# Attention over edges: four PSUM banks for z, one each for turned weights and sums, and the sum taken out first in each step

### What is the reference?

```python
for k in range(3):
    xl = x @ Wl[k] + bl[k]
    xr = x @ Wr[k] + br[k]
    ef = ea2 @ We[k]
    m = leaky_relu(xl[src2] + xr[dst2] + ef, 0.2)
    logit = m @ att[k]
    alpha = segment_softmax(logit, dst2, n)
    out = segment_sum(xl[src2] * alpha[:, None], dst2, n) + b_out[k]
    ...
```

### What was edited?

z gets four banks (two pairs of two chunks), so TensorE may write z of a pair while that of the pair before is still unread. The turned weights and the weighted sums give up their second bank, so each waits for the reader of the pair just before. On VectorE the accumulate of L1185 moves from behind the logit part to the head of the step.

```diff
--- before.py
+++ after.py
@@ -973,7 +973,7 @@
         "pair_max", "new_max", "shifts", "max_kept", "exp", "exp_turned", "exp_copied", "aggregated", "added", "sum_kept"))
     s_hot = [c.sem(f"{name}_onehots_in{h}") for h in range(2)]
     s_in, s_prep, s_fill = c.sem(f"{name}_rows_in"), c.sem(f"{name}_prep"), c.sem(f"{name}_filled")
-    B_Z, B_M, B_W, B_O = 0, 2, 4, 6
+    B_Z, B_M, B_W, B_O = 0, 4, 6, 7
     L_S, L_MSK, L_MT, L_EXP, L_AGG, L_ACC = 1, 2, 3, 4, 5, 6
     recp = c.recp.rearrange("p (c w) -> p c w", w=PW)
     WeB = c.G[:, 0:2, 0:D]
@@ -1068,8 +1068,8 @@
                         wait(pe, s_hot[(v // 2) % 2], 32 * (r * (UP // 4) + v // 4 + 1))
                     for e in range(2):
                         i = (v % 4) * 2 + e
-                        o, z = c.oT[:, i * P:(i + 1) * P], c.ps[:, B_Z + e, :]
-                        wait(pe, s_s, 2 * (q - 1) + e + 1)
+                        o, z = c.oT[:, i * P:(i + 1) * P], c.ps[:, B_Z + 2 * (v % 2) + e, :]
+                        wait(pe, s_s, 2 * (q - 2) + e + 1)
                         nc.tensor.matmul(z, o, tile_of(c.XRh, t), start=True, stop=False)
                         nc.tensor.matmul(z, o, tile_of(c.XRl, t), start=False, stop=False)
                         nc.tensor.matmul(z, c.eT[:, i * P:(i + 1) * P], c.WeR[:, :], start=False, stop=True).then_inc(s_z, 1)
@@ -1077,18 +1077,18 @@
                 b = v % 2
                 if live(q, NP):
                     wait(pe, s_exp, q + 1)
-                    wait(pe, s_w, q - 1)
+                    wait(pe, s_w, q)
                     for e in range(2):
-                        last = nc.tensor.transpose(c.ps[:, B_W + b, e * P:(e + 1) * P], c.PT[:, b, e * P:(e + 1) * P],
+                        last = nc.tensor.transpose(c.ps[:, B_W, e * P:(e + 1) * P], c.PT[:, b, e * P:(e + 1) * P],
                                                    c.ident[:, :])
                     last.then_inc(s_pT, 1)
                 q, v, _ = back(k, u, L_AGG, UP)
                 b = v % 2
                 if live(q, NP):
                     wait(pe, s_w, q + 1)
-                    wait(pe, s_acc, q - 1)
+                    wait(pe, s_acc, q)
                     for e in range(2):
-                        last = nc.tensor.matmul(c.ps[:, B_O + b, :], c.Wt[:, b, e * P:(e + 1) * P], c.G[:, 2 * v + e, 0:D],
+                        last = nc.tensor.matmul(c.ps[:, B_O, :], c.Wt[:, b, e * P:(e + 1) * P], c.G[:, 2 * v + e, 0:D],
                                                 start=(e == 0), stop=(e == 1))
                     last.then_inc(s_agg, 1)
             tiles = Tiles(nc, pe, c.tiles_p, PAIRS_AT[0], NP, 0, UP)
@@ -1102,7 +1102,7 @@
                 if live(q, NP):
                     wait(act, s_pT, q + 1)
                     wait(act, s_agg, q - 1)
-                    nc.scalar.activation(c.Wt[:, b, :], c.ps[:, B_W + b, 0:2 * P], ACT.Copy).then_inc(s_w, 1)
+                    nc.scalar.activation(c.Wt[:, b, :], c.ps[:, B_W, 0:2 * P], ACT.Copy).then_inc(s_w, 1)
                 q, v, _ = back(k, u, L_EXP, UP)
                 b = v % 2
                 if live(q, NP):
@@ -1136,18 +1136,24 @@
                 q, x, _ = back(k, u, L_ACC, UP)
                 tm, tq = of_max.of(k, u), of_sum.of(k, u)
                 jv, mv, qv = live(j, NP), live(m, NP), live(q, NP)
-                vb, mb, qb = v % 2, w % 2, x % 2
+                vb, mb = v % 2, w % 2
 
                 def add(e):
                     wait(dve, s_z, 2 * j + e + 1)
                     wait(dve, s_dot, 2 * j + e - 1)
                     wait(dve, s_got[2 * v + e], 16 * (r + 1))
-                    nc.vector.tensor_tensor(c.S[:, e, :], c.ps[:, B_Z + e, :], c.G[:, 2 * v + e, 0:D], ALU.add).then_inc(s_s, 1)
+                    nc.vector.tensor_tensor(c.S[:, e, :], c.ps[:, B_Z + 2 * vb + e, :], c.G[:, 2 * v + e, 0:D], ALU.add).then_inc(s_s, 1)
 
                 def dot(e):
                     wait(dve, s_s, 2 * j + e + 1)
                     nc.vector.scalar_tensor_tensor(c.S[:, e, :], c.S[:, e, :], 0.0, c.attB[:, :], ALU.max, ALU.mult,
                                                    accum_out=c.dot[:, 2 * vb + e:2 * vb + e + 1]).then_inc(s_dot, 1)
+                if qv:
+                    den, acc = c.den[:, bass.ds(tq, 1)], tile_of(c.ACC, tq)
+                    wait(dve, s_agg, q + 1)
+                    wait(dve, s_acc, q)
+                    nc.vector.scalar_tensor_tensor(acc, acc, c.scale[:, x % 4:x % 4 + 1], c.ps[:, B_O, :],
+                                                   ALU.mult, ALU.add).then_inc(s_acc, 1)
                 if jv:
                     add(0)
                 if mv:
@@ -1178,12 +1184,6 @@
                     wait(dve, s_lg, j)
                     nc.vector.scalar_tensor_tensor(c.lga[:, :], c.dot[:, 2 * vb:2 * vb + 2], 1.0 - SLOPE, G2,
                                                    ALU.mult, ALU.add).then_inc(s_lga, 1)
-                if qv:
-                    den, acc = c.den[:, bass.ds(tq, 1)], tile_of(c.ACC, tq)
-                    wait(dve, s_agg, q + 1)
-                    wait(dve, s_acc, q)
-                    nc.vector.scalar_tensor_tensor(acc, acc, c.scale[:, x % 4:x % 4 + 1], c.ps[:, B_O + qb, :],
-                                                   ALU.mult, ALU.add).then_inc(s_acc, 1)
                 if jv:
                     wait(dve, s_lga, j + 1)
                     wait(dve, s_msk, j - 1)
```

### Where does the old version spend its time?

The page is one execution under the profiler, slowest core; times in us unless marked ns, Lnnn a source line. Parts: engine busy times, 40 slices in busy tenths (PEclk is TensorE's granted clock), DMA queues, the critical chain, the costliest instruction groups (busy, mean ns, idle before and its releaser), DMA issues. The chain is left out here.

```text
span 6573.8 us, 93342 instructions
## 1 busy us (share of the span) xinstructions
PE 5087.5 (77%) x17000; PEld 2835.8 (43%) x17001; DVE 4732.4 (72%) x12089; ACT 2370.2 (36%) x5161; POOL 2929.1 (45%) x3024
## 2 busy tenths in 40 slices
PE   0018888678887678885788873888867899999989
PEld 0007722334443334442344431222223677777754
DVE  5024577389998789997899986756741688888865
ACT  0014200114443134442144430010011788888854
POOL 4777477014443044440144423746711655555500
PEclk9999999899998899997999986999988999999999
DMA  4023366125553145551255534756732766666620
GB/s 133 28 102 130 123 208 205 59 77 148 143 145 106 42 137 147 144 147 55 79 147 144 144 103 138 209 161 183 209 102 86 154 131 131 131 130 132 130 67 24
DMA packets 334138, 823.25 MB, mean 125 GB/s; under 512 B 60946, under 2 KB 78738, under 8 KB 333796
## 3 DMA queue, kind: packets, MB, share of 16 engines
q0 software_dynamic: 211712, 596.42, 35.1%
q1 hardware_dynamic: 122340, 225.89, 10.4%
HBM read 722.36 MB, written 99.73 MB: 125 GB/s over the span
## 5 line engine op out<-in xcount | busy, mean ns | idle before, releaser
L1048 POOL DMA_INDIRECT G<-table_att,idx x864 | 865.0, 1001 | 1054.2 <-PE ps L1091 897.8
L1091 PE MATMUL ps<-G,Wt 128*128 128x512 f32 x1728 | 849.9, 616 | 1.7 <-DVE ACC L1185 1.7
L878 PE MATMUL ps<-G,hot 128*128 128x512 f32 x1088 | 590.5, 635 | 237.6 <-DMA G<-table,idx 221.1
L815 POOL DMA_INDIRECT G<-table,idx x544 | 514.5, 946 | 403.2 <-ACT idx L803 236.5
L1073 PE MATMUL ps<-XRh,oT 128*128 x864 | 434.7, 503 | 298.3 <-DVE S L1145 216.5
L1145 DVE TENSOR_TENSOR S<-ps,G 128x512 f32<-128x512 f32 x864 | 589.9, 683 | 104.6 <-issue 86.5
L633 PE MATMUL ps<-W,xT 128*128 128x512 f32 x1408 | 640.4, 604 | 27.1 <-DVE MA L1855 26.9
L1149 DVE SCALAR_TENSOR_TENSOR S<-S,attB 128x512 f32<-128x512 f32 x864 | 600.5, 696 | 0.0
L1105 ACT ACTIVATE Wt<-ps 128x256 f32<-128x256 f32 x432 | 165.5, 383 | 1053.3 <-PE ps L1082 1053.1
L895 DVE TENSOR_TENSOR ACC<-ACC,ps 128x512 f32 x544 | 374.3, 688 | 184.2 <-PE ps L878 171.9
L1302 POOL DMA_INDIRECT X<-table_xr,idxr x272 | 434.7, 1598 | 94.0 <-issue 81.0
(11 more groups left out here) (289 smaller groups left out, 11723.1 us busy)
## 6 DMA issues: line engine op xcount, KB each, us to landing
oT<-hots_turned SPq DMA_DIRECT2D x216, 256.0 KB
hots_turned<-hTs SPq DMA_DIRECT2D x72, 256.0 KB
attrs_turned<-eTs SPq DMA_DIRECT2D x68, 256.0 KB, 2.0
eT<-attrs_turned SPq DMA_DIRECT2D x136, 128.0 KB, 2.9
G<-table_att,idx POOLq DMA_INDIRECT x864, 3.6
table_att<-out SPq DMA_DIRECT2D x48, 260.0 KB
by_dst<-pads SPq DMA_DIRECT2D x17, 560.0 KB, 6.9
wide<-by_dst SPq DMA_DIRECT2D x1, 9520.0 KB, 26.3
```

Of the source, the lines that this page charges most:

```text
L815: pool.indirect_dma_start(out=c.G[:, u, 0:width], out_offset=None, in_=table, in_offset=bass.IndirectOffsetOnAxis(ap=c.idx[:, u:u + 1], ax ...
L878: nc.tensor.matmul(c.ps[:, u, :], c.hot[:, u, :], c.G[:, u, 0:D], start=True, stop=True).then_inc(s.used, 1)
L1048: pool.indirect_dma_start(out=c.G[:, v, 0:TW], out_offset=None, in_=table, in_offset=bass.IndirectOffsetOnAxis(ap=c.idx16[:, v:v + 1], axis=0)
L1091: last = nc.tensor.matmul(c.ps[:, B_O + b, :], c.Wt[:, b, e * P:(e + 1) * P], c.G[:, 2 * v + e, 0:D], start=(e == 0), stop=(e == 1))
```

### How long did it take before?

| what | before |
|---|---|
| median of 3 runs | 6581.88 us (6580.55 to 6588.62) |
| the profiled execution: time, span | 6575.53 us, 6573.8 us |
| busy share of the span: PE, DVE, ACT, POOL | 77%, 72%, 36%, 45% |
| L1145 DVE S<-ps,G x864: busy, mean, idle before | 589.9 us, 683 ns, 104.6 us (issue 86.5) |
| L1149 DVE S<-S,attB x864: busy, mean | 600.5 us, 696 ns |
| L1091 PE ps<-G,Wt x1728: busy, mean, idle before | 849.9 us, 616 ns, 1.7 us |
| L1073 PE ps<-XRh,oT x864: busy, mean, idle before | 434.7 us, 503 ns, 298.3 us (DVE S L1145 216.5) |
| one step, small DVE operations: L1179 lga, L1190 lg, L1193 den | 0.16 us, 0.15 us, 0.21 us |
| window 1500 to 1600 us (first attention): PE, DVE busy | 88.62 us, 92.24 us |

### What happened to the run time?

The edit cost 0.85% of the run time.

The change made the kernel slower: 6638.74 us median of 4 runs (6637.47 to 6642.01) against 6581.36 us before (6580.55 to 6588.62). The ratio is 1.0085, with a 95% interval of 1.0068 to 1.0103. The profiled execution has a span of 6636.6 us against 6573.8 us.

A forecast was written before the change was run, and what follows sets the result against it. The prediction took VectorE to set the pace in the attention stages, with TensorE nearly as full. From 6582 us it took 45 us of reduction waits and added 13 us for the new order: 6550 us, range 6515 to 6590.

The forecast's parts named there:

- VectorE sets the pace, and TensorE's slow spells reach it through the turned logits: Attention stages: VectorE runs without gaps, about 4.24 us a step; slower TensorE leaves the reduction idle 58.0 us in 43 cases.
- Four z banks and the sum taken out first give back about 45 us of those waits: Reduction's waits in the attention stages: some 1.0 us given back in each of 43 cases, about 45 us.
- 0.3 us of waiting in each of the 43 cases: Waiting forecast to remain at half clock where the reduction's 1.35 us stood.
- the clock dips: After loop boundaries the granted clock falls for some us, with VectorE busy 3.57 of 5 us in such a window.
- The accumulate can leave its place for 0 to 0.07 us a step, 13 us in all: VectorE's steps: adjacent logit part and logit, plus address computation ahead of the moved accumulate, add 13 us over 432 steps.
- the open dependence and the address computation: VectorE: logit depends on the adjacent logit part; address computation precedes the moved accumulate; 0 to 0.07 us a step.
- The idle time of 86.5 us at the loop boundaries stays as it is: Idle time at the loop boundaries (issue), 86.5 us, forecast unchanged.
- The slower side: Attention steps: single-bank turns and exposed small operations add 0.15 us each, clock dips persist; about 6627 us; slower chance 0.13.

### Why was the prediction wrong?

**VectorE sets the pace, and TensorE's slow spells reach it through the turned logits: right.** The kernel before lost 58.0 us in 43 waits of the reduction. After the change the reduction never waits.

**Four z banks and the sum taken out first give back about 45 us of those waits: right in size, in part by luck.** The waits of the reduction fell by 58.0 us, and those of the accumulate for the weighted sum rose from 6.5 to 20.6 us, so 44 us net. But the prediction left 0.3 us of waiting in each of the 43 cases, and the clock dips left next to nothing: in the running steps the accumulate waited twice, 0.18 us each. The 14 us came from the last four or five steps of each of the three attentions, where TensorE and VectorE take turns at the single bank, up to 2.7 us at a time and mostly at the full granted clock. The prediction had no term for these steps. Elsewhere the single bank did not hurt: TensorE stood 364.4 us ahead of the weighted sum instead of 1.7, and with the new banks kept and VectorE's old order put back the kernel took 6505.45 us, 1.1% faster than before, while TensorE still waited 183.9 us for that bank. The Trainium skill, Perfetto Trace Analysis, section Matmuls, says that independent matmul groups should rotate through different PSUM banks so that reading out one overlaps the matmuls of the next. The trace agrees that TensorE waits where they don't, and shows that this cost nothing while VectorE was the slower engine, and some 14 us in the last steps.

**The accumulate can leave its place for 0 to 0.07 us a step, 13 us in all: wrong, and this is the main cause of the slower kernel.** The measured price is 0.27 us in an ordinary step and 0.48 us in the 54 steps with a loop boundary, about 122 us. With the longer waits in the last steps the stretch from the logit part to the next add took 698.3 us instead of 565.7, 132.6 us more. Two runs that cross order and banks show that the order is the cause. With the new banks and the old order the stretch took 565.4 us and the kernel 6505.45 us, 133 us less than the changed kernel. With the old banks and the accumulate moved behind the logit and the denominator update the stretch took 665.4 us and the kernel 6621.87 us, 44 us more than before.

What was mis-sized is the idea that moving an operation within VectorE's own sequence keeps its length. The prediction named the open dependence and the address computation, but its 0 to 0.07 us had no row with two small operations and nothing long between them to go by. Before, the 0.75 us accumulate stood between the logit part and the logit, two operations of 128x2, and the logit started 0.08 us before the accumulate's listed end and the denominator update 0.07 us after the logit. Now the logit starts 0.29 us after the start of the logit part, which itself lasts 0.16 us; the denominator update starts 0.14 us later and the accumulate 0.23 us after that. Two things that the accumulate had covered lie open: the sequencer's work for each operation (register arithmetic, a semaphore wait, the computing of a dynamic address), and the wait of the logit for the logit part. The first is the larger. With the denominator update put between the two, when the logit no longer had to wait for the logit part, it still started 0.27 us behind the operation ahead; in 24 steps of the changed kernel without an address computation it started 0.20 us behind the logit part. The two run side by side, so together they make 0.29. This share is read from the traces; no run took the sequencer's work out.

The Trainium skill, Perfetto Trace Analysis, section DVE / Act Engine Instruction, says that the listed time of such an operation runs until its write is acknowledged, and that only then is the semaphore pushed. The trace agrees: the address computation that waits for the logit part starts 0.04 us after that part's listed end (median), while that of the independent denominator update starts before the listed end of the logit.

Moving the small denominator update alone hardly helped: behind the accumulate it gave 6628.68 us, between logit part and logit 6618.03 us, against 6638.74 us. Small operations cover little of one another; the long one does.

**The idle time of 86.5 us at the loop boundaries stays as it is: wrong in size.** It rose to 104.6 us, about 0.3 us at each of the 54 boundaries, which now open with the accumulate.

**The slower side.** The strongest way to a slower end was forecast as open small operations at 0.15 us a step, together with engines taking turns at the single bank and clock dips that go on costing; it came to 6627 us. This is near the measured time, but by other terms: the dips were paid back, the open operations cost nearly twice that, and turns at the bank cost something only in the last steps. By the timeline of VectorE the measured terms are 133 us more at the end of the steps (the accumulate's longer wait is in it), 62 us less ahead of the reduction and 12 us less in the rest: 6581 + 133 - 62 - 12 = 6640 us, against 6638.74 measured. The 12 us are mostly shorter dot products, which the prediction had at nothing and which no run explains.

### What carries over to other kernels?

On the engine that sets the pace, treat a long operation among small ones as cover for the waits and the sequencer's work of those behind it: before moving it, read the start-to-start gaps around it and around a pair with nothing between, and charge the difference for every step. Idle columns show only part of this (here 56.8 us ahead of the logit), because the listed durations of small operations overlap or fill the gaps. When a change couples a buffer plan with a new order, cross them: here the buffers with the old order were worth 1.1% and the new order took more than that away. Look at the last steps of a stage apart: a wait that is free in the running steps can cost time there.

### What did the runs show that was not expected?

The dot product with the attention vector took 696 ns on average before and 682 to 684 ns in the changed kernel and in the experiments, with either set of banks; over 864 of them that is 10 us. No run here shows why.

A slower VectorE step bought back waits by itself: with the accumulate behind the denominator update and the old banks, the reduction's waits for TensorE fell from 58.0 to 16.4 us, and with 12 us less in the rest of the steps 100 us more in the end of the step became 44 us of time.
